# First mixture of experts in three groups of 3, 9 and 4 units, blocks of 256 slots, eight units finished between the last blocks

## The diff under test

The groups become 3, 9 and 4 units, and a block has 256 slots, so there are 19, 43 and 23 blocks, 85 in all (21,760 slots, before 46 x 512 = 23,552). Group 0's blocks begin once group 0 is scattered; the norms and routes of group 2 stand between the blocks of group 0. The projections of the time mixing come as pairs of units, one pair in six blocks, from block 14 on (none ahead of the blocks). From block 69 on, every second block is followed by the finishing of one unit, eight in all, and the output projection of a unit is issued one unit earlier than before. The reciprocal square root of the first norm is computed on ScalarE by Ln and Exp in place of a power on GpSimd. Buffers and their gathers are laid out anew (ten gather buffers in place of eight).

```diff
-GROUPS = 2
-GU = UNITS // GROUPS
-GT = GU * TILES
-QUADS = GT * 2 // 4 + E - 1
+BLK = 2 * P
+GROUP_UNITS = (tuple(range(0, 3)), tuple(range(3, 12)), tuple(range(12, 16)))
+GROUP_BLOCKS = [len(units) * TOK * 2 // BLK + E - 1 for units in GROUP_UNITS]
+GROUP_OF = [(g, k) for g in range(GROUPS) for k in range(GROUP_BLOCKS[g])]
...
+        BLOCKS = len(GROUP_OF)
+        BASE, PITCH, FINISH = 14, 6, 69
+        INSIDE = (BLOCKS - FINISH + 1) // 2
+        def pair_at(j):
+            return divmod(j - BASE, PITCH)
+        def finish_at(j):
+            return (j - FINISH) // 2 if j >= FINISH and (j - FINISH) % 2 == 0 else None
...
 # GpSimd
-            for u in range(UNITS):
-                pool.wait_ge(sig["r_var"], u + 1)
-                G.tensor_tensor(RRS[:, u * TILES:(u + 1) * TILES], RVE[:, u * TILES:(u + 1) * TILES],
-                                CST[:, C_NHALF:C_NHALF + TILES], ALU.pow).then_inc(sig["r_rstd"], 1)
...
+            for u in GROUP_UNITS[0]:
+                gather(u)
             pool.wait_ge(sig["g_ve"], 1)
             G.tensor_tensor(GMS[:, 4, :], GMS[:, 3, :], NSC[:, 1, :], ALU.pow).then_inc(sig["g_rstd"], 1)
-            for u in range(GU):
+            scaled = 0
+            for u in GROUP_UNITS[1]:
                 gather(u)
-            for u in range(GU, UNITS):
+                if u >= GROUP_UNITS[1][0] + 1:
+                    row_scale(scaled)
+                    scaled += 1
+            while scaled < INSIDE:
+                row_scale(scaled)
+                scaled += 1
+            for u in GROUP_UNITS[2]:
                 gather(u)
-                row_scale(u - GU)
-            for u in range(GU, UNITS):
-                row_scale(u)
+                row_scale(scaled)
+                scaled += 1
+            while scaled < UNITS:
+                row_scale(scaled)
+                scaled += 1
...
 # ScalarE
+            def row_scale(u):
+                tiles = slice(u * TILES, (u + 1) * TILES)
+                act.wait_ge(sig["r_var"], u + 1)
+                act_fn(RVE[:, tiles], RVE[:, tiles], ACT.Ln).then_inc(sig["r_log"], 1)
+                act.wait_ge(sig["r_log"], u + 1)
+                act_fn(RRS[:, tiles], RVE[:, tiles], ACT.Exp, scale=-0.5).then_inc(sig["r_rstd"], 1)
...
-                act_fn(XTI, PB[3][:, :]).then_inc(sig["t_xt"], 1)
+                act_fn(XTI, PB[3][:, 0:BLK]).then_inc(sig["t_xt"], 1)
...
 # TensorE
-                mm(PB[4 + c % 2][:, :], WE[j % 3][:, c * P:(c + 1) * P], XTI, start=True,
+                mm(PB[4 + c % 2][:, 0:BLK], WE[j % 3][:, c * P:(c + 1) * P], XTI, start=True,
                    stop=True).then_inc(sig["t_hp"], 1)
...
-                if u < UNITS:
-                    output_rows(u)
+                if u == 0:
+                    output_rows(0)
+                if u + 1 < UNITS:
+                    output_rows(u + 1)
...
             pe.wait_ge(prepared, 1)
-            for n in range(2):
-                project(n)
-            pe.wait_ge(sig["s_slot"], GROUPS)
-            pe.wait_ge(late_loaded, 16 * 7)
+            late = GROUP_UNITS[2]
+            pe.wait_ge(sig["s_slot"], 1)
             transpose_tile(0)
-            for j in range(GROUPS * QUADS):
-                v, at = after_tile(j)
+            for j in range(BLOCKS):
+                v, at = pair_at(j)
...
+                if j == 2:
+                    count(1)
+                if 7 <= j < 7 + len(late):
+                    if j == 7:
+                        pe.wait_ge(sig["s_slot"], 2)
+                    transpose_rows(late[j - 7])
+                if 8 <= j < 8 + len(late):
+                    route(late[j - 8])
+                if j == BASE - 1:
+                    count(2)
+                if 0 <= v < UNITS // 2 and at in (1, 2):
+                    if j == BASE + 1:
+                        pe.wait_ge(prepared, 2)
+                        pe.wait_ge(sig["s_slot"], 3)
+                    project(2 * v + at - 1)
+                if j == FINISH - 4:
+                    pe.wait_ge(late_loaded, 16 * 7)
                     batch_mean()
...
+                if finish_at(j) is not None:
+                    finish(finish_at(j))
```

More of the change, by code:

```diff
@@ L47 @@
 C_END = C_BACK + 4 * (HD + 1)
-GROUPS = 2
-GU = UNITS // GROUPS
-GT = GU * TILES
-QUADS = GT * 2 // 4 + E - 1
-SLOTS = QUADS * TOK
+BLK = 2 * P
+GROUP_UNITS = (tuple(range(0, 3)), tuple(range(3, 12)), tuple(range(12, 16)))
+GROUPS = len(GROUP_UNITS)
+UNIT_GROUP = [g for g in range(GROUPS) for _ in GROUP_UNITS[g]]
+GROUP_BLOCKS = [len(units) * TOK * 2 // BLK + E - 1 for units in GROUP_UNITS]
+GROUP_OF = [(g, k) for g in range(GROUPS) for k in range(GROUP_BLOCKS[g])]
+GT = max(len(units) for units in GROUP_UNITS) * TILES
+FULLS = GT * P // BLK
 S_TRI = 0
@@ L171, in build @@
         late_loaded = sem("late_loaded")
-        zero_filled = sem("zero_filled")
-        scattered = [sem(f"scattered{u}") for u in range(UNITS)]
+        zero_filled = [sem(f"zero_filled{g}") for g in range(GROUPS)]
+        moved = [sem(f"moved{u}") for u in range(UNITS)]
         weights_in = [sem(f"weights_in{i}") for i in range(3)]
@@ L211, in build @@
         GK = STAT[:, 272:400].rearrange("p (k n) -> p k n", k=2)
[L212 to L216, removed]
+        MV2 = STAT[:, 400:416].rearrange("p (k i m) -> p k i m", k=2, m=2)
+        VE2, RSTD2 = (STAT[:, c:c + 8].rearrange("p (k i) -> p k i", k=2) for c in (416, 424))
+        RMV = W1[:, 3072:3200].rearrange("p (n m) -> p n m", m=2)
+        RVE, RRS = W1[:, 3200:3264], W1[:, 3264:3328]
         def by_expert(ap):
@@ L225, in build @@
         TRI, ONES = QMf[:, S_TRI:S_TRI + P], QMf[:, S_ONES:S_ONES + P]
-        REV, FULL = QMf[:, S_REV:S_REV + E], QMf[:, S_FULL:S_FULL + E]
-        QUAD, KEEP = QMf[:, S_QUAD:S_QUAD + QUADS], QMf[:, S_KEEP:S_KEEP + GT * E]
+        REV, FULL = QMf[:, S_REV:S_REV + E], QMf[:, S_FULL:S_FULL + FULLS]
+        QUAD = QMf[:, S_QUAD:S_QUAD + max(GROUP_BLOCKS)]
+        KEEP = [QMf[:, S_KEEP + units[0] * TILES * E:S_KEEP + (units[-1] + 1) * TILES * E] for units in GROUP_UNITS]
         B2T, IOTA = QMf[:, S_B2:S_B2 + E], QMf[:, S_IOTA:S_IOTA + E]
-        R_LG, R_Q = by_expert(W1[:, 0:256]), by_expert(W1[:, 256:512])
@@ L230, in build @@
[L230 to L237, removed]
@@ L248, in build @@
[L248 to L253, removed]
+        R_LG, R_Q, R_ONE = W1[:, 0:288], W1[:, 288:576], W1[:, 576:1152]
+        R_MASK, R_POS, R_PR = W1[:, 1152:1440], W1[:, 1440:1728], W1[:, 0:576]
@@ new lines, in build @@
+        R_M1, R_M2, R_X, R_EX = (W1[:, 1728 + 36 * k:1764 + 36 * k] for k in range(4))
+        R_QD, R_END, R_BASE = (W1[:, 1872 + 8 * k:1880 + 8 * k] for k in range(3))
+        R_SF = W1[:, 1896:1968]
+        R_EJ = W1[:, 1968:2011]
+        R_KQ = W1[:, 0:E * FULLS].rearrange("p (e k) -> p e k", e=E)
+        R_OH, R_P0, R_P1, R_JE = (W1[:, c:c + 344] for c in (0, 344, 688, 1152))
+        LOGITS0 = tuple(PB[b][:, 0:len(units) * TILES * E] for b, units in zip((7, 2, 2), GROUP_UNITS))
+        COUNTS = ((PB[6][:, 0:96], PB[3][:, 0:96]), (PB[0][:, 0:288], PB[1][:, 0:288]), (PB[1][:, 0:128], PB[1][:, 128:256]))
@@ new lines, in row_bank, with output_bank @@
+        def row_bank(u):
+            return PB[0 if u in GROUP_UNITS[2] else 4 + u % 2]
+        def output_bank(u):
+            return PB[3 if u > (len(GROUP_OF) - 69 + 1) // 2 and u % 2 else 0]
+        ZEROS = W2f[:, 0:2944]
+        ZERO_PARTS = (2, 4, 2)
+        WE = [W2f[:, 1024 * k:1024 * k + 1024] for k in range(3)]
+        XI = [W2f[:, 3072 + BLK * k:3072 + BLK * (k + 1)] for k in range(2)]
+        XNTf = XNT[:, :, :].rearrange("p n d -> p (n d)")
+        XTI = XNTf[:, 0:BLK]
+        BIAS = [(XNTf if c < 2 else TB[:, :])[:, BLK + 85 * (c % 2):BLK + 85 * (c % 2 + 1)] for c in range(H0C)]
@@ L254, in build @@
+        BIAS2 = TB[:, BLK + 170:BLK + 255]
+        HID = W1[:, 2048:3072]
+        YTI = TB[:, 0:BLK]
+        YI = (SC[:, 4096:4096 + BLK], SC[:, 4096 + BLK:4608])
+        YG = [(ap[:, 0:512], ap[:, 512:1024]) for ap in (SC[:, 4608:5632], W1[:, 3072:4096])]
+        YG += [(W2f[:, 3584:4096], HTf[:, 3584:4096])]
+        YG += [(ap[:, 0:512], ap[:, 512:1024]) for ap in (
+            QMf[:, 0:1024], QMf[:, 1024:2048], HTf[:, 0:1024], HTf[:, 1024:2048], HTf[:, 2048:3072],
             W1[:, 0:1024], W1[:, 1024:2048])]
@@ L1478, in finish @@
                     cell_input(u - 2)
[L1480 to L1485, removed]
-            for n in range(2):
-                take_inputs(n)
-            for stage in (weigh_terms, logarithm, weigh_outputs):
-                for n in range(2):
-                    stage(n)
-            act.wait_ge(sig["s_bias"], GROUPS)
-            copy_tile(0)
-            for j in range(GROUPS * QUADS):
-                v, at = after_tile(j)
-                inside = v <= UNITS // 2 - 1
+            for g in range(2):
+                units = GROUP_UNITS[g]
+                row_scale(units[0])
+                for u in units:
```

(183 more changed lines are left out.)

218 lines of the change are left out of this document (94 added, 124 removed).

## The program it belongs to

```python
xn = layernorm(x)
x = x + time_mixing(xn) + moe(xn)      # this stage is what the change touches
xn = layernorm(x)
x = x + cell_scan(xn) + block(xn)      # 256 recurrent steps, then attention and a second mixture

def moe(x, Wr, br, W1, b1, W2, b2):    # 8 experts, 512 hidden, top 2
    logits = x @ Wr + br
    gate = softmax(logits at the two largest, -inf elsewhere)
    h = relu(x @ W1[e] + b1[e])        # for each expert e
    out = sum_e gate[e] * (h @ W2[e] + b2[e])

def time_mixing(x):                    # projections r, k, v of x mixed with the token before it,
    ...                                # a recurrence over the 256 tokens with exp and log,
    ...                                # a norm whose mean and variance run over all tokens of a batch entry,
    return normed @ W_o.T
```

## The kernel as it stood

| | value |
|---|---|
| median of 3 runs | 3323.85 us |
| profiled execution, its own time | 3321.66 us |
| its span | 3319.9 us |
| busy share of the span: TensorE, VectorE, ScalarE, GpSimd | 80%, 82%, 50%, 62% |
| first mixture, 147 to 566 us: TensorE busy | 418.8 of 419 us |
| the same stretch: VectorE, ScalarE busy | 255.1 us, 258.2 us |
| 53.7 to 147 us: TensorE busy, GpSimd busy | 34.7, 72.9 of 93.3 us |
| 566 to 770 us: TensorE, VectorE, GpSimd busy | 88.3, 97.2, 100.7 of 204 us |

### Its profile

The page is one execution under the profiler, slowest core; times in us unless marked ns, Lnnn a source line. Parts: engine busy times, 40 slices in busy tenths (PEclk is TensorE's granted clock), DMA queues, the critical chain, the costliest instruction groups (busy, mean ns, idle before and its releaser), DMA issues. The chain is left out here.

```text
span 3319.9 us, 60175 instructions
## 1 busy us (share of the span) xinstructions
PE 2642.8 (80%) x21724; PEld 1892.4 (57%) x21724; DVE 2713.1 (82%) x4964; ACT 1655.7 (50%) x2904; POOL 2066.3 (62%) x1446
## 2 busy tenths in 40 slices
PE   5499999347988889898989897776777677777778
PEld 4144444235766667676767665555555555555555
DVE  7588850557999989899989998898888888888883
ACT  1266665116666566565656654444444444444431
POOL 5760007725767677777767675767776676767661
PEclk9699999568999999999999998988989898989886
DMA  6232334100000000000000000000000000000001
GB/s 247 73 137 102 102 129 155 51 8 1 2 2 2 2 2 2 2 2 2 2 2 2 2 14 14 1 1 1 1 2 1 1 1 2 1 2 1 1 0 51
DMA packets 42753, 93.39 MB, mean 28 GB/s; under 512 B 7344, under 2 KB 17232, under 8 KB 41168
## 3 DMA queue, kind: packets, MB, share of 16 engines
q1 hardware_dynamic: 34256, 72.46, 6.3%
q0 software_dynamic: 8192, 16.79, 1.6%
HBM read 52.52 MB, written 36.70 MB: 27 GB/s over the span
## 5 line engine op out<-in xcount | busy, mean ns | idle before, releaser
L422 POOL TENSOR_TENSOR SC<-SC,HT 128x512 f32<-128x512 f32 x512 | 622.2, 1231 | 647.2 <-DVE SC L1097 647.2
L496 ACT ACTIVATE SC<-SC 128x512 f32<-128x512 f32 x512 | 318.3, 622 | 862.8 <-DVE SC L1089 862.8
L829 PE MATMUL PB<-SC,CST 128*128 128x128 f32 x4096 | 546.4, 290 | 163.1 <-POOL SC L428 132.7
L829 PEld LDWEIGHTS PB<-SC,CST 128*128 128x128 f32 x4096 | 505.6, 200 | 274.7 <-POOL SC L428 211.6
L428 POOL TENSOR_TENSOR SC<-SC,HT 128x1024 f32<-128x1024 f32 x256 | 601.5, 2350 | 4.1 <-DVE SC L1097 4.1
L848 PE MATMUL PB<-W 128*128 128x128 f32 x2048 | 337.6, 333 | 215.8 <-ACT W L496 206.6
L434 POOL TENSOR_TENSOR SC<-SC 128x512 f32<-128x512 f32 x256 | 433.8, 1695 | 74.8 <-DVE SC L1086 74.8
L848 PEld LDWEIGHTS PB<-W 128*128 128x128 f32 x2048 | 309.3, 239 | 243.2 <-ACT W L496 230.6
L1097 DVE SCALAR_TENSOR_TENSOR SC<-SC,SM 128x512 f32<-128x512 f32 x512 | 393.7, 802 | 12.4 <-ACT SC L496 9.8
L496 ACT ACTIVATE W<-PS 128x768 f32<-128x768 f32 (+1 forms) x512 | 330.5, 699 | 126.9 <-PE PS L743 126.8
L496 ACT ACTIVATE SC<-SC,SM 128x512 f32<-128x512 f32 x512 | 369.7, 722 | 16.7
(11 more groups left out here) (305 smaller groups left out, 4736.2 us busy)
## 6 DMA issues: line engine op xcount, KB each, us to landing
W<-in_WE SPq DMA_DIRECT2D x46, 512.0 KB, 3.6
slots_in<-W SPq DMA_DIRECT2D x8, 1472.0 KB, 18.7
W<-slots_in SPq DMA_DIRECT2D x46, 256.0 KB, 3.8
slots_out<-SC SPq DMA_DIRECT2D x23, 256.0 KB, 2.3
slots_out<-HT SPq DMA_DIRECT2D x23, 256.0 KB, 2.0
out<-X SPq DMA_DIRECT2D x16, 256.0 KB, 2.3
slots_in<-RX,SLOT POOLq DMA_INDIRECT x128, 2.3
QM<-in_W1b SPq DMA_DIRECT2D x1, 1024.0 KB, 5.3
```

The source lines that it names most:

```text
L422: G.tensor_tensor(v3(rows(BS, h)), v3(rows(St, h)), half_bj(BT[:, st, :], h), ALU.mult).then_inc(sig["bs_ready"], 1)
L496: return nc.scalar.activation(dst, src, fn, **kw)
L829: last = mm(SUMS.rearrange("p (i l) -> p i l", l=4), ident, pq[:, :, 4 * m:4 * m + 4], start=(m == 0), stop=(m == NS // 4 - 1))
```

## On the chip

The kernel now needs 2.4% less time.

The changed kernel takes 3245.7 us (median of 4 runs, 3243.41 to 3251.11), the kernel before 3324.53 us on the same chip: a ratio of 0.9758, 95% interval 0.9740 to 0.9777. That is 79 us faster. The profiled execution has a span of 3245.5 us.

The account below looks back on a forecast made before the run. It took scattering, then TensorE's blocks, then unit-by-unit finishing to bound the first 750 us. Blocks ending near 560 us and finishing near 650 instead of 750.5 gain 100 us: 3222 us, 3195 to 3258 in 8 cases of 10.

Parts of the forecast that it names:

- the earlier start: Group 0's scatter: with three units, choosing ends near 28 us and blocks begin near 65 us; some 80 us earlier, half lost.
- the eight units hidden between the blocks: Late blocks: eight finishings between them, paced by GpSimd's gathers at about 10 us a unit, add 26 us.
- The first block begins near 65 us and block 19 waits for group 1's scatters until about 185 us.: Start of blocks: 24 scatters at 1.3 to 1.5 us, then group 1's 72 scatters, begun near 82, end near 185 us.
- the early start is half lost in that wait: Ahead of block 19: group 0's 19 blocks don't fill the time, so some 80 us of early start are half lost.
- From there 4.2 us a block and 5.1 us a projection: After block 19's wait: 66 blocks of 4.2 us take 277 us, 14 projections of 5.1 us take 72, ending at 534.
- The blocks then end near 560 us, eight units inside.: End of the blocks: 534 us plus 26 us for eight finishings between them, near 560.
- Gathers pace the units inside at about 10 us, and eight more at 10 us and a tail follow: Finishing: GpSimd's gathers take about 10 us a unit; the other eight units and a tail end near 650 us.
- The rival that it named: Small blocks bound by chain or weight loads: 6.6 us each, blocks end near 705, kernel 3362 us; chance of slower 0.04.
- The rsqrt on ScalarE is worth a few us at most.: First norm: computing its rsqrt on ScalarE gains a few us at most.

## Afterwards

### Why the prediction was partly right

**The main cause of the 79 us** is that the finishing of a unit no longer waits for its own output projection, which is now issued one unit ahead. That alone, put into the kernel before, takes it from 3329.1 to 3297.3 us. In the changed kernel with all finishing put back after the last block (3255.3 us, still 74 us under the kernel before on its chip), taking the projection's lead away costs 50 us: 3305.2 us. The remaining 24 us come with the regrouping, its earlier gathers and GpSimd's order there, which weren't run apart. The two help each other, as 32 and 24 make 56 and together they give 74. The traces agree: the finishing ends at 750.5 us before, at 718.1 with the lead alone, at 736.5 with the regrouping alone and at 681.3 with both. With the lead alone nine units still keep GpSimd's pace of 11.1 us. Hiding eight units between the blocks is worth some 8 us, by spans of single executions, and nothing in the kernel before, without the lead: 3325.8 of 3329.1 us, where TensorE waited 5.7 us for each norm with the blocks standing still and the last eight units were gathered only behind them.

From the changed kernel itself, with its units between the blocks, the lead wasn't taken away. There the gathers pace 13 of the 16 units, and the trace divides the gain so: GpSimd's last gather ends 21 us earlier, and from it to the end of the finishing it is 20 us in place of 75, as three units follow in 5.6 us each where seven followed in 10.2. Of these 55 us the lead alone gave 32 in the kernel before; that fewer units are left behind the last gather is read from the trace and not shown by a run.

The prediction took the mechanism of the gain from another place: the earlier start and the eight units hidden between the blocks. It forecast 3222 us with a range of 3195 to 3258, and 3245.7 us came: 79 us gained where 102 were forecast. That the time lies in the range is partly luck: the blocks ended 49 us late, and a part behind them that was sized 24 us too long gave half of that back. Its steps:

- *The first block begins near 65 us and block 19 waits for group 1's scatters until about 185 us.* Both times came, 65.6 and 185.3 us, though the scatters of the two groups began later, at 33.9 and 90.4 us in place of 28 and 82; they took 1.3 us each, the low end of what was assumed, and the two misses cancel. It also said that the early start is half lost in that wait. TensorE idles only 13.0 us there, but in the end the start is wholly lost: with all finishing after the last block, the finishing begins at 584.7 us, before the change at 582.5.
- *From there 4.2 us a block and 5.1 us a projection, so that six blocks and two projections take 35.4 us.* **This is the step that failed.** They take 39.75 us. Blocks of 256 slots do run in 3.9 us where nothing stands in the way, and no engine's busy time fills the period (VectorE's 35 to 37 us, which the prediction left out here, come nearest). But in each pair of units ScalarE, in program order, waits 1.5 us for VectorE's exponents and then runs 1.91 us before it copies what TensorE needs; TensorE idles 2.4 us and in four of the six pairs its granted clock falls after it (0.81 from 353.8 to 363 us, 1.00 in the 12 us after). That block takes 8.0 to 8.4 us, or 6.4 where the clock holds. A first theory, that VectorE's work set the period, fell: leaving out its reciprocal, 6.7 us of that work, left it at 39.75 us; moving the two exponentials one block later then brought 39.75 down to 36.6 us and the kernel from 3243.0 to 3217.3 us. So, without the reciprocal, the stall is worth 3.1 us a pair, of 4.35 us that were missed; most of the rest is in the blocks with a projection, which take 9.8 us where 9.3 were forecast. With the reciprocal kept the move wasn't run. The prediction compared ScalarE's busy time with TensorE's and not the order in which ScalarE waits.
- *The blocks then end near 560 us, eight units inside.* The last store is at 609 us. TensorE reaches the end of block 69 about 47 us later than forecast: 26 us from the six whole pairs up to block 58, the rest from block 18, from the last pair, and from a wait of 5.5 us for the last unit's statistics with the clock down behind it.
- *Gathers pace the units inside at about 10 us, and eight more at 10 us and a tail follow: 90 us behind the last block.* The pace is 11.1 us, but only 66 us follow the last block, since four units, not eight, were still to be gathered then, and the last three need 5.6 us each. This gave back 24 of the 49 us.
- *It counted the finishing as paced by gathers throughout, and so gave the projection's lead no term at all*, though the wait of 4.5 us stood in its rows of the kernel before. The rival that it named, blocks of 6.6 us bound by the chain between TensorE and ScalarE, came true in one block of six. That rival's sum isn't right in itself: 185 us, 66 blocks of 6.6 us and 72 us of projections give 693 us, 718 with the 26 us for the units inside, and not 705.
- *The rsqrt on ScalarE is worth a few us at most.* Not run alone.

The Trainium skill, in "PSUM — Partial Sum Buffer", section "Engine vs sequencer instructions", says that the queues of ScalarE, VectorE and GpSimd are strictly first in, first out. The trace agrees: ScalarE's copy for TensorE starts at 356.69 us, as the exponential that had waited ends, though the sums that it copies were done at 354.8 us.

### What to carry to other kernels

Before a serial chain is hidden between other work, take the waits out of it: issued one step ahead, a short product that every step waits for brought 32 us here by itself, and without that the engine, in program order, carried most of the wait into the work that was to hide it. For an engine that serves two streams, look at where in its order a long instruction waits for another engine, not at its busy share: moved one block later, the same work stops holding up the other stream. And an early start pays only if nothing later on the path waits for the same thing as before.

### What was not expected of the hardware

TensorE's clock can answer to a short gap. After it idled 2.37 us, four matmuls took 1.91 us in place of 1.03, the lower of its two levels (1.2 and 2.4 GHz), and by 361.97 us they took 1.03 again. So the gap costs about twice its own length: the block takes 8.2 us in place of 3.9. It isn't certain: behind the same wait the clock fell in four of six pairs and held in two, where the block takes 6.4 us. The Trainium skill, "TensorE: Matmul & The Clock Gate", section "What's actually happening", says that the throttled state is the default and that activity lifts it; the trace agrees, with a granted clock of 0.81 from 353.8 to 363 us and 1.00 in the kernel where that gap is gone.
